# Decay attention: the product across chunks computed head by head in half the array's rows, a pair's heads into two banks

## The chip, the cores and the metric

One core of one Trainium2 chip runs the whole program. The metric is the device time of one execution in microseconds (us), the median over the runs; lower is better. Engines are named as in the profile: PE (TensorE, matmuls), PEld (TensorE's weight loads), DVE (VectorE), ACT (ScalarE), POOL (GpSimd).

## What is computed

The program is a block of four residual layers on x of shape 2 x 1024 x 128: a differential attention, a mixture of experts, an attention with decay, and the mixture of experts again. The change lies in the third alone. Cut to that:

```python
def step(carry, inp):                       # one token
    S, z = carry
    qt, kt, vt, at = inp
    S = at[..., None, None] * S + kt[..., :, None] * vt[..., None, :]
    z = at[..., None] * z + kt
    num = jnp.einsum('bhk,bhkv->bhv', qt, S)
    den = jnp.einsum('bhk,bhk->bh', qt, z) + eps
    return ((S, z), num / den[..., None])
q = _elu_plus_one(q); k = _elu_plus_one(k)  # 16 heads of 64
a = jax.nn.sigmoid(x @ Wa + ba + DECAY_BIAS_SHIFT)
out, = scan(step, ...)
return out @ Wo
```

## The kernel before

`decay_attention` handles the 2048 tokens as 16 chunks (steps t = 0 to 15) of 128 tokens. In a chunk, the recurrence becomes matrix products. Each output has two parts: what comes from within the chunk (scores of queries with keys, weighted by the decay, times the values) and what comes across from earlier chunks (the queries times the state S). Values carry a 65th column of ones (VW = 65), so that the same product gives the numerator and the denominator.

Heads go in pairs. QT holds the queries transposed: for a pair hp, rows 0 to 63 are the first head's 64 dimensions and rows 64 to 127 the second's. S is laid out the same way as [128, 8 pairs, 2, 65], and is block diagonal: rows 0 to 63 have the first head's state in `S[.., hp, 0]` and zeros in `S[.., hp, 1]`, rows 64 to 127 the other way round. One matmul with all 128 rows therefore gives a pair's 130 columns, half of whose terms are zeros.

A step has four slots of four heads each (i = 0 to 3). In `slot`, PE issues three pieces in order:

- `across_chunks` (L1737): two matmuls of 128 rows x 128 weight columns, 130 columns moving, into the bank OX. It waits until the slot before has been combined (`comb_done`), so OX and OI are both free.
- `within_chunk` (L1745): four matmuls, 128 rows, 65 columns moving, into the bank OI. It waits for the weights WB of the slot (`w_done`, from DVE's `weigh`, L2055).
- `scores` of the next slot (L1725): four matmuls of 64 rows, that is, half the array's rows each, 128 columns moving. The two heads of a pair write two different banks of AT.

Between slots PE does other work of the step: `state` (L1764, 128 rows x 64 weight columns), the projections of the next chunk's keys, values and queries (L1655, L1676), transposes (L1692, L1704), and `project_out` (L1711) behind slot 3. The order is written out by hand in `step`, and every engine runs its own fixed list with semaphores between them.

On DVE, `combine` (L2063, L2067) multiplies OX by the decay eL of each head into ox, and adds OI to ox into O. Behind slot 3's combine come `reciprocals` (L2074, L2076) and `weigh` for slot 0 of the next step (L2055). In steps 5, 9 and 13 `mark_experts` (L150 to L155) stands ahead of slot 3's combine. A float32 matmul shows as two matmul instructions and two weight loads in the trace, so a group of x4 is two matmuls of the program.

Of the kernel before, what the change touches and what calls it, by code (L numbers as in the profile page):

```python
# [9 lines left out]
ALU = mybir.AluOpType  # L10
# [3 lines left out]
P = 128  # L14
# [20 lines left out]
def from_(t, lo):  # L35

    return not isinstance(t, int) or t >= lo
# [1467 lines left out]
def decay_attention(nc, X, ident, weights, LR, norm, route):  # L1505
# [3 lines left out]
    VW = DH + 1  # L1509
    EPS, SHIFT = 1e-6, 2.0  # L1510

    with ExitStack() as ctx:
        def sb(name, shape, dt=F32):
            return ctx.enter_context(nc.sbuf_tensor("d_" + name, shape, dt))

        def sem(name):
            return nc.alloc_semaphore("d_" + name)
# [13 lines left out]
        la, L, nL, eL, wk = (sb(n, [P, NT, H]) for n in ("la", "L", "nL", "eL", "wk"))  # L1531
        dec = sb("dec", [P, NT, HP])
        S = sb("S", [P, HP, 2, VW])
# [5 lines left out]
        QT = sb("QT", [P, 2, HP, P])  # L1539
# [6 lines left out]
        ox = sb("ox", [P, 4, VW])  # L1546
# [8 lines left out]
        def psum(name, shape):  # L1555
            return ctx.enter_context(nc.psum_tensor("d_" + name, shape, F32))

        PA, AT = psum("PA", [P, 2, 512]), psum("AT", [P, 2, 512])
        OI, OX = psum("OI", [P, 512]), psum("OX", [P, 512])
# [11 lines left out]

        LR0 = AT[:, 1]
        laB = etmp[:, 2].rearrange("p (h n) -> p h n", n=P)
        first_values = (SU[:], TR[:].rearrange("p j n -> p (j n)"))
        lq_loaded = [sem(f"lq_loaded{b}") for b in range(2)]
        wax_ready, wo_turned, wo_copied, wor_done, lab_ready, rows_done, best_d, lx_ready = map(
# [61 lines left out]
        with nc.Block() as block:  # L1638
# [13 lines left out]
            def _(pe):  # L1652
# [76 lines left out]
                def across_chunks(t, b, i):  # L1729

                    if i or from_(t, 1):
                        pe.wait_ge(comb_done, t * 4 + i)
                    if from_(t, 1) and i % 2 == 0:
                        pe.wait_ge(supd_done, t * 2 + (i // 2 - 1))
                    for j in range(2):
                        hp = 2 * i + j
                        last = nc.tensor.matmul(OX[:, 2 * j * VW:2 * (j + 1) * VW], QT[:, b, hp, :],  # L1737
                                                S[:, hp].rearrange("p h v -> p (h v)"), start=True, stop=True)
                    last.then_inc(inter_done, 1)

                def within_chunk(t, b, i):
# [27 lines left out]
                def slot(t, b, i, last=False):  # L1769
                    across_chunks(t, b, i)  # L1770
                    within_chunk(t, b, i)
                    if i < 3:
                        scores(t, b, i + 1)
                    elif not last:
                        scores(t + 1, 1 - b, 0)
# [41 lines left out]
                for h in range(HG):  # L1817
                    last = nc.tensor.matmul(LR0[:, h * P:(h + 1) * P], laB[:, h], triu[:], start=True, stop=True)
# [3 lines left out]
                for g in range(2):  # L1822
                    last = nc.tensor.transpose(LTP[:, g * P:(g + 1) * P],
                                               L[:, 8 * g:8 * g + 8].rearrange("p t h -> p (t h)"), ident[:])
# [204 lines left out]
            def _(dve):  # L2029
# [28 lines left out]
                def combine(t, b, i):  # L2058
                    dve.wait_ge(intra_done, t * 4 + (i + 1))
                    if i == 0 and from_(t, 2):  # L2060

                        dve.wait_ge(yn_done, t - 1)
                    nc.vector.tensor_tensor(ox[:], OX[:, 0:4 * VW].rearrange("p (h v) -> p h v", v=VW),  # L2063
                                            eL[:, bass.ds(t, 1), 4 * i:4 * i + 4].rearrange("p o h -> p (o h)")
                                            .unsqueeze(2).to_broadcast([P, 4, VW]), ALU.mult).then_inc(ox_ready, 1)
                    dve.wait_ge(ox_ready, t * 4 + (i + 1))
                    nc.vector.tensor_tensor(O[:, b, 4 * i:4 * i + 4].rearrange("p h v -> p (h v)"), OI[:, 0:4 * VW],  # L2067
                                            ox[:].rearrange("p h v -> p (h v)"), ALU.add).then_inc(comb_done, 1)
# [40 lines left out]
                def step(t, b, last=False):  # L2109
                    first = isinstance(t, int) and t == 0  # L2110
                    n, nb = t + 1, 1 - b
                    combine(t, b, 0)
                    weigh(t, 1)
                    if t >= 2:
                        statistics(t - 2)
                    if not first:
                        update(t - 1, 1)
                    if not last:
                        elu_keys(n, nb)
                    combine(t, b, 1)  # L2120
                    weigh(t, 2)
                    update(t, 0)
                    if t >= 2:
                        moments(t - 2)
                        choose(t - 2)
                    combine(t, b, 2)
                    weigh(t, 3)
                    if not last:
                        elu_queries(n, nb)
                    if t >= 2 and (t - 2) % 4 == 3:  # L2130
                        mark_experts(nc, choices, route, t - 5, 4)
                    combine(t, b, 3)
                    reciprocals(t, b)
                    if not last:
                        weigh(n, 0)
                    if not first:
                        add_out(t - 1)
# [52 lines left out]
def program(nc, io, out, upto="all"):  # L2190
    NT = 16
    with ExitStack() as ctx:
# [54 lines left out]
        if upto not in ("attn_a", "ffn1"):  # L2247
            with nc.cleanup_on_exit():
                decay_attention(nc, X, ident, (WQ, WK, WV, WOX, WAX, ba, d_loaded), scratch["lr"], norm,
                                route)  # L2250
# [36 lines left out]
```

## Time and profile before

| | |
|---|---|
| median of 3 runs | 1192.77 us (1192.74 to 1192.81) |
| the profiled execution | 1190.38 us |
| its span, first to last instruction | 1188.6 us |
| the loop over chunks, in the span | about 700 to 1008 us |
| PE busy over the span | 86% |
| DVE, ACT, POOL busy over the span | 63%, 63%, 37% |
| granted TensorE clock, mean | 0.938 |

A share of busy time over the span mixes four layers. For this change only the stretch from about 700 to 1008 us counts, and inside it the starts of PE's groups: a matmul's recorded end is modelled and overlaps the next one, so durations of PE are not added up here; the distance from one start to the next is read instead.

### The profile page before, as it was taken

Reading aid. Unit: us, or ns where it says so; the run is one execution under the profiler, and the core shown is the slowest. Engines: PE = TensorE matmul, PEld = TensorE weight load, DVE = VectorE, ACT = ScalarE, POOL = GpSimd, SP = SyncE. Lnnn points to the kernel's source line nnn. Section 1 sums busy time; section 2 is a strip of 40 time slices with the busy share of each in tenths; the row PEclk is TensorE's granted clock in tenths of the full one; section 3 lists DMA queues with packets and bytes.
Section 4 is the critical chain, followed back from the end, with each engine's and each line's share of the span. In section 5 each row is a group of like instructions: output and inputs, shape, how many; then the busy total and the mean of one; then the engine's idle time right before and its main releaser. Section 6 shows DMA issues by size and latency. Waiting matters only on the chain. (4 is left out here: it accounts for less than half of the span.)

```text
span 1188.6 us, 26075 instructions
## 1 busy us (share of the span) xinstructions
PE 1020.5 (86%) x9820; PEld 701.2 (59%) x9820; DVE 753.2 (63%) x1519; ACT 743.8 (63%) x1496; POOL 437.4 (37%) x580
## 2 busy tenths in 40 slices
PE   6889999999999998468789499999999997488883
PEld 3333333333333345368789467888887876488783
DVE  6799999999999988822223545565666565422223
ACT  4658888888887875344445375766676664445453
POOL 3641222122112222155454034544445443455541
PEclk9889999999999999779999589999999999699997
DMA  2332111111111005231111221111121210111113
GB/s 68 105 110 82 34 51 28 30 43 42 29 29 37 21 2 183 57 113 39 34 37 30 76 72 67 56 53 72 37 73 36 73 37 1 56 36 34 39 34 120
DMA packets 40033, 64.65 MB, mean 54 GB/s; under 512 B 10024, under 2 KB 21032, under 8 KB 37992
## 3 DMA queue, kind: packets, MB, share of 16 engines
q1 hardware_dynamic: 31736, 50.14, 13.5%
q0 software_dynamic: 4992, 10.23, 3.2%
q10 hardware_dynamic: 3184, 2.63, 0.7%
q8 instruction: 81, 1.33, 0.5%
q14 instruction: 40, 0.33, 0.1%
HBM read 47.86 MB, written 14.68 MB: 53 GB/s over the span
## 5 line engine op out<-in xcount | busy, mean ns | idle before, releaser
L890 ACT ACTIVATE PB<-S 128x512 f32<-128x512 f32 x576 | 307.9, 597 | 71.0 <-PE S L696 66.2
L996 DVE TENSOR_REDUCE mx<-S 128x2 f32<-128x1024 f32 (+1 forms) x192 | 207.6, 1128 | 7.6 <-PE S L682 7.6
L958 POOL TENSOR_SCALAR_AFFINE_SELECT PB<-PB 128x512 f32<-128x512 f32 x128 | 79.0, 635 | 306.6 <-ACT PB L890 306.5
L1477 DVE TENSOR_TENSOR m_hs<-m_gs,m_UP 128x512 f32<-128x512 f32 x78 | 53.7, 688 | 211.5 <-ACT m_gs L1368 178.1
L731 PE MATMUL PV<-PB,VP 128*32 128x256 f32 (+2 forms) x2432 | 177.7, 379 | 0.0
L696 PE MATMUL S<-W 50*128 50x512 bf16 (+3 forms) x768 | 123.9, 328 | 4.9 <-ACT PB L890 4.2
L1320 PE MATMUL m_GP<-m_xt,m_wgu 128*128 128x128 f32 x624 | 88.4, 286 | 40.1 <-ACT m_xt L1364 30.7
L1268 POOL DMA_INDIRECT yd_rows<-m_ys,m_target x78 | 76.6, 982 | 116.5 <-DVE m_ys L1484 107.2
L1364 ACT ACTIVATE m_xt<-m_XT 128x128 f32<-128x128 f32 x78 | 21.6, 277 | 143.3 <-PE m_XT L1311 78.6
L1320 PEld LDWEIGHTS m_GP<-m_xt,m_wgu 128*128 128x128 f32 x624 | 78.9, 198 | 45.5 <-issue 45.4
L682 PE MATMUL S<-W 48*128 48x512 bf16 (+3 forms) x640 | 94.3, 326 | 13.2 <-DVE mx L992 4.9
L1262 POOL DMA_INDIRECT m_xs<-xn_rows,m_source x78 | 75.8, 972 | 48.9 <-DVE m_source L1452 25.7
L731 PEld LDWEIGHTS PV<-PB,VP 128*32 128x32 f32 x2432 | 51.6, 108 | 69.1 <-issue 59.4
L682 PEld LDWEIGHTS S<-W 48*128 48x128 bf16 x640 | 26.8, 94 | 107.9 <-issue 43.9
L1320 PE MATMUL m_UP<-m_xt,m_wgu 128*128 128x128 f32 x624 | 88.4, 288 | 0.0
L1329 PE MATMUL m_YP<-W,m_hs 128*128 x624 | 86.0, 283 | 1.2 <-DVE m_ys L1484 1.2
L1374 ACT ACTIVATE m_wgu<-W 128x1024 f32 x78 | 82.5, 1058 | 5.9 <-DVE m_etab L1457 4.9
L986 DVE TENSOR_REDUCE mx<-S 128x8 f32<-128x1024 f32 x64 | 78.3, 1223 | 11.4 <-PE S L675 10.7
L1320 PEld LDWEIGHTS m_UP<-m_xt,m_wgu 128*128 128x128 f32 x624 | 81.7, 204 | 0.0
L1329 PEld LDWEIGHTS m_YP<-W,m_hs 128*128 128x128 f32 x624 | 79.5, 200 | 1.6 <-issue 1.6
L1856 ACT ACTIVATE d_enegs<-d_PA 128x512 f32<-128x512 f32 x64 | 37.8, 590 | 66.2 <-PE d_PA L1655 61.8
L1889 ACT ACTIVATE d_DM<-d_LQ,d_nL 128x128 f32<-128x128 f32 x252 | 78.1, 388 | 0.0
(310 smaller groups left out, 1946.6 us busy)
## 6 DMA issues: line engine op xcount, KB each, us to landing
d_LQ<-l_rows SPq DMA_DIRECT2D x15, 1024.0 KB, 4.7
W<-qk_parts SPq DMA_DIRECT2D x210, 32.0 KB
qk_parts<-OT SPq DMA_DIRECT2D x24, 256.0 KB, 3.0
W<-qk_parts SPq DMA_DIRECT2D x30, 96.0 KB
W<-in_L_ffn_w_gate SPq DMA_DIRECT2D x1, 2048.0 KB, 9.5
W<-in_L_ffn_w_up SPq DMA_DIRECT2D x1, 2048.0 KB, 14.5
xn_rows<-m_XN SPq DMA_DIRECT2D x8, 256.0 KB, 2.3
m_GB<-yd_rows SPq DMA_DIRECT2D x8, 256.0 KB, 5.5
```

The costliest lines, as they stand in the source:

```text
L682: ins = nc.tensor.matmul(S1[:, b, a, 256 * k:256 * k + w], QS[base:base + KR, s, h, qb * P:(qb + 1) * P], KS[base:base + KR, s, h, c * 512 ...
L696: ins = nc.tensor.matmul(S2[:, j % 3, col:end], KS[base:base + KM, s, h, kb * P:(kb + 1) * P], QS[base:base + KM, s, h, q0:q0 + end - col] ...
L731: ins = nc.tensor.matmul(PV[32 * u:32 * u + 32, shift + col:shift + end], VP[:, g, kb, u // 2, :], PB[:, slot, col:end], start=(kb == 0 an ...
L890: nc.scalar.activation(PB[:, j % NPB, :], S2[:, j % 3, :], ACT.Exp, scale=SC).then_inc(exp_done, 1)
L958: nc.gpsimd.affine_select(out=tri, in_=tri, compare_op=ALU.is_ge, fill=0.0, base=0, pattern=[[0, U], [1, P]], channel_multiplier=-1).then_ ...
L986: nc.vector.reduce_max(mx[:, g % 2, 2].rearrange("p a h q -> p (a h) q")[:, :, q:q + 2], S1[:, b].rearrange("p a (h j k) -> p (a h) j k", ...
L996: nc.vector.reduce_max(mx[:, g % 2, c, :, heads[0], qb], S1[:, b, :, 0:w], AX.X)\
L1268: pool.indirect_dma_start(out=YD[:, :], out_offset=bass.IndirectOffsetOnAxis(ap=target[:, s:s + 1], axis=0), in_=ys[:, s % YB], in_offset= ...
L1320: last = nc.tensor.matmul(H[:, s % 2, j * P:(j + 1) * P], wgu[:, s % 2, k, j * P:(j + 1) * P], xt[:, s % 2], start=True, stop=True)
L1329: last = nc.tensor.matmul(YP[:, 0:P], hs[:, s % 2, j * P:(j + 1) * P], WD[:, bass.ds(e, 1), j, :].rearrange("p o d -> p (o d)"), start=(j ...
L1374: nc.scalar.activation(wgu[:, s % 2], W3[:, 0:2 * n].rearrange("p (k e f) -> p k e f", k=2, e=E) [:, :, bass.ds(e, 1), :].rearrange("p k o ...
L1889: last = nc.scalar.activation(DM[:, i, j % 2, j // 2], LQ[:, b, h], ACT.Exp, bias=nL[:, t, h:h + 1])
```

## The change

Each head's product across chunks is now its own matmul with only its 64 rows: four matmuls of 64 rows x 128 weight columns with 65 columns moving take the place of two with 128 rows and 130 columns. The first head of each pair writes columns 0 to 129 of OX, the second writes columns 260 to 389 of OI, which lie behind the 260 columns that `within_chunk` writes. On DVE the multiplication by eL is split into two instructions, one for each bank, each 128 x 130.

```diff
+        across = (OX[:, 0:2 * VW], OI[:, 4 * VW:6 * VW])
...
                     for j in range(2):
                         hp = 2 * i + j
-                        last = nc.tensor.matmul(OX[:, 2 * j * VW:2 * (j + 1) * VW], QT[:, b, hp, :],
-                                                S[:, hp].rearrange("p h v -> p (h v)"), start=True, stop=True)
+                        for a in range(2):
+                            q = slice(64 * a, 64 * a + 64)
+                            last = nc.tensor.matmul(across[a][:, j * VW:(j + 1) * VW], QT[q, b, hp, :], S[q, hp, a],
+                                                    start=True, stop=True)
                     last.then_inc(inter_done, 1)
...
-                    nc.vector.tensor_tensor(ox[:], OX[:, 0:4 * VW].rearrange("p (h v) -> p h v", v=VW),
-                                            eL[:, bass.ds(t, 1), 4 * i:4 * i + 4].rearrange("p o h -> p (o h)")
-                                            .unsqueeze(2).to_broadcast([P, 4, VW]), ALU.mult).then_inc(ox_ready, 1)
+                    for a in range(2):
+                        last = nc.vector.tensor_tensor(ox[:].rearrange("p (j a) v -> p a j v", a=2)[:, a],
+                                                       across[a].rearrange("p (j v) -> p j v", v=VW),
+                                                       eL[:, t, 4 * i:4 * i + 4].rearrange("p (j a) -> p a j", a=2)[:, a]
+                                                       .unsqueeze(2).to_broadcast([P, 2, VW]), ALU.mult)
+                    last.then_inc(ox_ready, 1)
```

PE's list around slot 2 of a step, before (shapes are those of the output; the scores are half-row matmuls though their output has 128 rows):

```order
L1704 MATMUL d_TR<-ident,d_YN 128x128 x4
L1737 MATMUL d_OX<-d_S,d_QT 128x130 x2
L1745 MATMUL d_OI<-d_V,d_WB 128x65 x4
L1725 MATMUL d_AT<-d_QT,d_KT 128x128 x4
L1692 MATMUL d_TR<-ident,d_Kn 128x128 x4
```

The same place with the change:

```order
L1706 MATMUL d_TR<-ident,d_YN 128x128 x4
L1742 MATMUL d_OX<-d_S,d_QT 128x65
L1742 MATMUL d_OI<-d_S,d_QT 128x65
L1742 MATMUL d_OX<-d_S,d_QT 128x65
L1742 MATMUL d_OI<-d_S,d_QT 128x65
L1750 MATMUL d_OI<-d_V,d_WB 128x65 x4
L1727 MATMUL d_AT<-d_QT,d_KT 128x128 x4
L1694 MATMUL d_TR<-ident,d_Kn 128x128 x4
```

Nothing changes its place. The piece across chunks stands between two pieces of 128 rows, the transposes and the products within the chunk, and is itself of 64 rows now.

DVE's list at the end of a step, before (slot 3's combine, the reciprocals, the next step's first weigh):

```order
L2063 TENSOR_TENSOR d_ox<-d_OX,d_eL 128x260
L2067 TENSOR_TENSOR d_O<-d_OI,d_ox 128x260
L2074 TENSOR_SCALAR d_rd<-d_O 128x16
L2076 RECIPROCAL d_rd<-d_rd 128x16
L2055 TENSOR_TENSOR d_WB<-d_AT,d_DM 128x512
```

And with the change:

```order
L2069 TENSOR_TENSOR d_ox<-d_OX,d_eL 128x2x65
L2069 TENSOR_TENSOR d_ox<-d_OI,d_eL 128x2x65
L2075 TENSOR_TENSOR d_O<-d_OI,d_ox 128x260
L2082 TENSOR_SCALAR d_rd<-d_O 128x16
L2084 RECIPROCAL d_rd<-d_rd 128x16
L2057 TENSOR_TENSOR d_WB<-d_AT,d_DM 128x512
```

One instruction more stands ahead of everything that PE waits for there.

## Rows read from the trace of the kernel before

**Rows 1.** Busy time by stretch: microseconds, then each engine's busy time (instructions), granted clock.
```profile
core 0: us, PE busy (x) PEld busy (x) DVE busy (x) ACT busy (x) POOL busy (x), PEclk, DMA share, GB/s
740.00:760.00 20.00, 19.91 (x182) 16.56 (x180) 12.12 (x30) 12.66 (x30) 10.15 (x14) 1.00 0.15 54
840.00:860.00 20.00, 19.91 (x181) 16.47 (x179) 12.38 (x31) 13.62 (x34) 9.14 (x13) 1.00 0.15 54
```

**Rows 2.** PE in order of time, end of step 6 and start of 7: start, length.
```profile
830.21 0.61 PE L1737 MATMUL d_OX<-d_S,d_QT 128*128 128x130 f32 x4
830.66 1.00 PE L1745 MATMUL d_OI<-d_V,d_WB 128*128 128x65 f32 x8
831.59 0.71 PE L1725 MATMUL d_AT<-d_QT,d_KT 64*128 64x128 f32 x8
832.23 2.12 PE L1711 MATMUL d_SU<-d_WOX,d_YTS 128*128 128x136 f32 x16
834.19 0.61 PE L1737 MATMUL d_OX<-d_S,d_QT 128*128 128x130 f32 x4
834.89 1.11 PE L1745 MATMUL d_OI<-d_V,d_WB 128*128 128x65 f32 x8
835.93 0.71 PE L1725 MATMUL d_AT<-d_QT,d_KT 64*128 64x128 f32 x8
```

**Rows 3.** PE, narrow windows: single instructions around the scores between 831.3 and 832.5 us.
```profile
831.38 0.28 PE L1745 MATMUL d_OI<-d_V,d_WB 128*128 128x65 f32 x1
831.59 0.38 PE L1725 MATMUL d_AT<-d_QT,d_KT 64*128 64x128 f32 x2
...
831.80 0.39 PE L1725 MATMUL d_AT<-d_QT,d_KT 64*128 64x128 f32 x4
...
832.02 0.28 PE L1725 MATMUL d_AT<-d_QT,d_KT 64*128 64x128 f32 x2
...
832.45 0.40 PE L1711 MATMUL d_SU<-d_WOX,d_YTS 128*128 128x136 f32 x2
```

**Rows 4.** PE, narrow windows: a change of form absent (830.1), then within_chunk's second instruction twice.
```profile
830.10 0.28 PE L1676 MATMUL d_PA<-d_xc,d_WQ 128*128 128x128 f32 x1
830.21 0.28 PE L1737 MATMUL d_OX<-d_S,d_QT 128*128 128x130 f32 x1
...
830.71 0.39 PE L1745 MATMUL d_OI<-d_V,d_WB 128*128 128x65 f32 x2
...
835.05 0.39 PE L1745 MATMUL d_OI<-d_V,d_WB 128*128 128x65 f32 x2
```

**Rows 5.** Weight loads by form, 720 to 980 us: count, busy us, mean ns.
```profile
L1745 PEld LDWEIGHTS d_OI<-d_V,d_WB 128*128 128x128 f32 x432 | 52.4, 191 | 4.4 <-DVE d_WB L2055 4.4
L1725 PEld LDWEIGHTS d_AT<-d_QT,d_KT 64*128 64x128 f32 x438 | 29.0, 188 | 3.7
L1764 PEld LDWEIGHTS d_SU<-d_V,d_KS 128*64 128x64 f32 x448 | 15.7, 140 | 3.5 <-issue 0.2
```

**Rows 6.** DVE in order of time, end of step 6.
```profile
831.99 0.69 DVE L2033 SCALAR_TENSOR_TENSOR d_QT<-d_PA,d_etmp 128x512 f32<-128x512 f32 x1 [0.87 <-ACT d_etmp L1858]
832.59 0.42 DVE L2063 TENSOR_TENSOR d_ox<-d_OX,d_eL 128x260 f32<-128x260 f32 x1
834.21 0.63 DVE L2055 TENSOR_TENSOR d_WB<-d_AT,d_DM 128x512 f32<-128x512 f32 x1
```

**Rows 7.** DVE by form, 740 to 980 us: mean ns behind the busy time.
```profile
L2063 DVE TENSOR_TENSOR d_ox<-d_OX,d_eL 128x260 f32<-128x260 f32 x51 | 21.6, 424 | 27.6 <-PE d_OI L1745 27.5
L2093 DVE TENSOR_TENSOR X<-X,d_SU 128x128 f32<-128x128 f32 x12 | 3.4, 281 | 0.0
```

**Rows 8.** PE in order of time, first and last plain step boundary, and one behind mark_experts.
```profile
738.77 0.61 PE L1737 MATMUL d_OX<-d_S,d_QT 128*128 128x130 f32 x4
739.47 0.32 PE L1745 MATMUL d_OI<-d_V,d_WB 128*128 128x65 f32 x1
...
987.05 0.61 PE L1737 MATMUL d_OX<-d_S,d_QT 128*128 128x130 f32 x4
987.76 0.32 PE L1745 MATMUL d_OI<-d_V,d_WB 128*128 128x65 f32 x1
...
814.85 0.71 PE L1737 MATMUL d_OX<-d_S,d_QT 128*128 128x130 f32 x4
815.90 0.32 PE L1745 MATMUL d_OI<-d_V,d_WB 128*128 128x65 f32 x1 [0.33 <-DVE d_WB L2055]
```

## The prediction

> **What bounds the kernel now.** I began with busy time by stretch. Within the loop over chunks PE is busy 19.91 of 20 us at the full clock, DVE 12 and ACT 13 [rows 1], so in this stage time is PE's order of work, and an instruction more on PE is paid for unless PE waits there. A busy PE also hides waits, since its ends are modelled. So next I read PE's starts in order of time [rows 2]. A slot goes across (0.45 us to the next start), within (0.93), scores (0.64). At the step boundary the same piece across takes 0.70 (834.19 to 834.89) instead of 0.45: PE waits there for DVE's weigh, which runs from 834.21 for 0.63 [rows 6]. That wait of 0.25 is the only one that recurs in a step.
>
> Third, I read single instructions where PE goes from matmuls of 128 rows to matmuls of 64 rows and back. This is what the change does once more in each slot.
> - In step with itself, PE starts an instruction every 0.11 us: 830.10, then 830.21, from one piece of 128 rows into the next, with nothing lost [rows 4]. Within, with 65 columns, also goes at 0.11: 8 instructions in 0.93, of which 0.21 is the way out [rows 2, 3].
> - Into the half rows: from the last instruction within (831.38) to the first pair of scores (831.59) is 0.21, so 0.10 is lost; to the second pair (831.80) it is again 0.21, another 0.10 lost [rows 3].
> - Out again: from the last pair (832.02) to the output projection (832.23) 0.21, and to its second instruction (832.45) 0.22: 0.10 lost twice [rows 3].
>
> The second loss on either side is a weight load not made ahead. Where PE stood still before within, the second instruction came 0.16 after the first (834.89, 835.05), and 0.05 after it where PE had not stood still (830.66, 830.71) [rows 2, 4].
>
> **The change, part by part.**
>
> *The matmuls themselves.* Two matmuls (4 instructions, 130 columns) become four (8 instructions, 65 columns) in pairs, one pair on each half. The scores show that two halves do run beside each other: their rows come x2 with one start, and pairs advance by 0.11 [rows 3]. But 65 columns in place of 130 save nothing: within has 65 columns too and still goes at 0.11, because each instruction loads 128 weight columns, and a load of 64 rows lasts 188 ns against 191 for 128 rows [rows 5]. So four pairs at 0.11 take the place of four instructions at 0.11: 0.
>
> *The two changes of form in each slot.* Ahead of across stands work of 128 rows in all but a few slots, behind it within. Entry costs 0.10. From its first start to that of within I take 0.16 + 2 x 0.11 + 0.21 = 0.59 (the second instruction as within's after a standstill, since it has 65 columns as well; the way out as that of the scores), against 0.45 now: 0.14. Within then starts without its weight made ahead, and takes 1.04 (834.89 to 835.93) in place of 0.93 [rows 2]: 0.10. Sum 0.34 us a slot. The upper end is the scores' own length, 0.64 in place of 0.59, and 0.40 a slot in all. The lower end is half, 0.17, if what the scores lose is in part theirs and not that of the form. A gain here I exclude unless the loads get shorter (rival A).
>
> For this place the Trainium skill has a rule (TensorEngine Tiling (Array Packing), Key Properties): changing the tiling mode, not only the tile, drains the engine. That speaks against this change. Taken at its word, the next start would come at the recorded end of the last matmul; the rows have it 0.07 earlier, so I take the rows, and the strict reading becomes rival B.
>
> *DVE.* One product of 128x260 (424 ns) becomes two of 128x130. The nearest row is the addition of 128x128 that also reads a bank, 281 ns [rows 7]; two make 0.56, so +0.14 a slot. Bounds: 0 (two halves of the old length) and +0.42 (no shorter than before). In slots 0 to 2 this is covered: DVE has 8 us of 20 idle, and other work of PE stands between a combine and the next across. At the boundary it is not, because combine, reciprocals and weigh are the chain for which PE waits [rows 6]. The waits moved are none; the instruction behind the longer combine is weigh, and within waits for that.
>
> *The sum.* There are 64 slots.
> - Slots 1 and 2 of steps 0 to 14: 30 x 0.34 = 10.2.
> - Slot 3 together with slot 0 of the next step, 14 boundaries from 738.77 to 987.05 [rows 8]. At the 11 plain ones PE comes to across 0.34 + 0.10 later, and across takes 0.59 in place of 0.70, so within starts 0.33 later; DVE would let it start 0.14 later, so PE decides, and the wait of 0.25 is eaten up. Within's 0.10 was already paid there. 11 x 0.33 = 3.6. At the 3 behind mark_experts within waits longer (1.05 us, 814.85 to 815.90), and DVE's 0.14 decides: 0.4.
> - Six slots at the loop's ends, where PE waits for longer chains or stands in half rows already: 0 to 2.0, I take 1.0.
>
> Together 10.2 + 3.6 + 0.4 + 1.0 = 15.2. The profiled execution took 1190.38 and would take 1205.6. The median of the runs is 0.2% above it (1192.77); I add the same 15.2 to it: **1208.0 us**, 1.3% slower. With 0.40 a slot the boundaries cost 0.44 each, the ends 1.5 and the sum is 18.7 (1211.5); with 0.17 a slot they fall to DVE's 0.14, the ends to 0.5, and the sum is 7.6 (1200.4).
>
> **The rivals.**
>
> *A, faster: a half-row load takes half the time.* If the loads of 64 rows let a pair advance in 0.055 (half of 0.11; that a smaller load can be shorter is seen in the state's, with 64 weight columns in 140 ns [rows 5]), and the form changed at no cost, across would shrink from 0.45 to 0.22 in slots 1 and 2: 30 x -0.23 = -6.9. The boundaries would gain nothing, since DVE lets within start there, 14 x 0.14 = +2.0 later; the ends -0.5. Sum -5.4, 1187.4 us. It decides as soon as block, entry and exit take under 0.45 together. Against it: 188 ns a load, pairs of scores at 0.11, and a loss of 0.4 on every way in and out. Chance 0.03. The Trainium skill promises this side (TensorEngine Tiling (Array Packing), Theoretical Speedup): where the contraction is at most 64, tiling gives up to 2x. By it, across would halve as above; no row here shows it for 65 columns with 128 weight columns.
>
> *Same: the change of form is free here*, because it was the scores' semaphores that cost. Then only the boundaries move, +2.0: 1194.8. Against it: across and within wait on semaphores too and lose nothing. Chance 0.03.
>
> *B, slower still: a full drain.* If each start waits for the recorded end, 0.07 more on the way in and out, a slot costs 0.48 and a boundary 0.61: 14.4 + 11 x 0.61 + 0.5 + 1.5 = 23.1, or 1215.9. Chance 0.07.
>
> *C: the halves do not run beside each other,* so the change does not do what it says, for instance because OI is one of the two banks. Then eight instructions at 0.11 make across 1.03, a slot +0.78, a boundary +1.21, and the sum some 42 (1235). Against it: the scores, which are built alike. Chance 0.02.
>
> *Half price* (0.17 a slot, 1200.4): 0.07. The forecast has 0.78.
>
> **How the numbers follow.** The forecast's own range is 1203.5 to 1212. Adding most of B and of the half price gives 1201 to 1216, with under 2 in 10 outside. A measurement can tell about 0.2% (2.4 us) from no change: faster takes A (0.03), same the free change (0.03), and the rest, 0.94, is slower.
>
> **What would show it.** The new line across chunks should come as x8 with 64 rows, pairs 0.11 apart, some 0.6 from its first start to within's; within 1.04 in every slot, not only at boundaries; no wait of within at plain boundaries; the two products on DVE near 0.28 each; the loop some 15 us longer, and nothing else moved. I am wrong if pairs advance by clearly less than 0.11, if the entry comes 0.11 after the piece before it, or if instructions of the two halves start one after the other.

## The result, and the profile after

The change makes the kernel slower. The median of 10 runs is 1205.03 us (1201.92 to 1214.38), against 1192.24 us for 10 runs of the kernel before (1188.95 to 1197.6). The ratio is 1.0116, 95% interval 1.0091 to 1.0140: 1.2% slower, where the forecast had 1.3% and 1208.0 us. The medians lie 12.8 apart; the forecast's sum was 15.2.

A plain step of the changed kernel, read as [rows 2] were: PE in order of time, end of step 6 and start of 7 (start, length; the two halves alternate in the list, so they come as single rows; the first row is from a narrow window, and `...` stands for rows left out).

```profile
839.65 0.28 PE L1678 MATMUL d_PA<-d_xc,d_WQ 128*128 128x128 f32 x1
839.85 0.32 PE L1742 MATMUL d_OX<-d_S,d_QT 64*128 64x65 f32 x1
839.86 0.32 PE L1742 MATMUL d_OI<-d_S,d_QT 64*128 64x65 f32 x1
840.01 0.27 PE L1742 MATMUL d_OX<-d_S,d_QT 64*128 64x65 f32 x1
...
840.12 0.27 PE L1742 MATMUL d_OX<-d_S,d_QT 64*128 64x65 f32 x1
...
840.24 0.27 PE L1742 MATMUL d_OX<-d_S,d_QT 64*128 64x65 f32 x1
...
840.44 1.11 PE L1750 MATMUL d_OI<-d_V,d_WB 128*128 128x65 f32 x8
841.48 0.72 PE L1727 MATMUL d_AT<-d_QT,d_KT 64*128 64x128 f32 x8
842.12 2.12 PE L1713 MATMUL d_SU<-d_WOX,d_YTS 128*128 128x136 f32 x16
844.17 0.32 PE L1742 MATMUL d_OX<-d_S,d_QT 64*128 64x65 f32 x1
...
844.77 1.11 PE L1750 MATMUL d_OI<-d_V,d_WB 128*128 128x65 f32 x8
```

The halves do run beside each other: their starts lie 0.01 apart. The first pair starts 0.20 after the last instruction ahead of it (839.65, 839.85), where instructions of one form follow each other after 0.11: the entry costs 0.10. A pair follows the one before it after 0.11, save the second, which comes after 0.16 (839.85, 840.01). The way out, from the last pair to within, is again 0.20 (840.24, 840.44). From the first pair to within is 0.59 (839.85 to 840.44), against 0.45 before; within now takes 1.04 in slot 3 too (840.44 to 841.48), against 0.93. At the boundary, across starts 2.05 after the output projection (842.12, 844.17), against 1.96 before, and goes on to within in 0.60 without a wait, where it was 0.70 with one [rows 2].

Busy time by stretch, beside [rows 1]: PE is busy without a gap, while PEld and DVE stay nearly as they were.

```profile
core 0: us, PE busy (x) PEld busy (x) DVE busy (x) ACT busy (x) POOL busy (x), PEclk, DMA share, GB/s
740.00:760.00 20.00, 20.00 (x190) 15.94 (x188) 11.91 (x34) 12.65 (x31) 9.14 (x13) 1.00 0.16 58
```

Weight loads of the product across, 740 to 980 us, beside [rows 5] (count, busy us, mean ns):

```profile
L1742 PEld LDWEIGHTS d_OX<-d_S,d_QT 64*128 64x128 f32 x190 | 24.6, 186 | 14.0 <-issue 11.1
```

DVE's two products at the same boundary, beside [rows 6] and [rows 7]:

```profile
841.53 0.69 DVE L2038 SCALAR_TENSOR_TENSOR d_QT<-d_PA,d_etmp 128x512 f32<-128x512 f32 x1 [0.52 <-ACT d_etmp L1863]
842.14 0.28 DVE L2069 TENSOR_TENSOR d_ox<-d_OX,d_eL 128x130 f32<-128x130 f32 x1
842.34 0.28 DVE L2069 TENSOR_TENSOR d_ox<-d_OI,d_eL 128x130 f32<-128x130 f32 x1
842.66 0.43 DVE L2075 TENSOR_TENSOR d_O<-d_OI,d_ox 128x260 f32<-128x260 f32 x1
843.76 0.63 DVE L2060 TENSOR_TENSOR d_WB<-d_AT,d_DM 128x512 f32<-128x512 f32 x1
```

Weigh ends at 844.39, before PE goes on from across to within (844.77): at a plain boundary PE no longer waits for DVE there.

Where the time went in the whole loop is read from the starts of the output projection, sixteen in all; a projection is named here after the step whose output it projects, which it does at the end of the next step. Of the changed kernel (first product across chunks; the projections of steps 0, 6, 7, 13 and 15):

```profile
704.27 0.32 PE L1742 MATMUL d_OX<-d_S,d_QT 64*128 64x65 f32 x1 [1.10 <-ACT d_dec L1947]
...
741.88 0.38 PE L1713 MATMUL d_SU<-d_WOX,d_YTS 128*128 128x136 f32 x1
...
862.13 2.12 PE L1713 MATMUL d_SU<-d_WOX,d_YTS 128*128 128x136 f32 x16
...
882.14 2.12 PE L1713 MATMUL d_SU<-d_WOX,d_YTS 128*128 128x136 f32 x16
...
1002.53 2.12 PE L1713 MATMUL d_SU<-d_WOX,d_YTS 128*128 128x136 f32 x16
...
1023.62 3.97 PE L1713 MATMUL d_SU<-d_WOX,d_YTS 128*128 128x136 f32 x16 [0.73 <-issue]
```

The same places of the kernel before:

```profile
700.69 0.38 PE L1737 MATMUL d_OX<-d_S,d_QT 128*128 128x130 f32 x1 [1.10 <-ACT d_dec L1942]
...
736.81 0.38 PE L1711 MATMUL d_SU<-d_WOX,d_YTS 128*128 128x136 f32 x1
...
851.23 2.12 PE L1711 MATMUL d_SU<-d_WOX,d_YTS 128*128 128x136 f32 x16
...
870.22 2.12 PE L1711 MATMUL d_SU<-d_WOX,d_YTS 128*128 128x136 f32 x16
...
985.10 2.12 PE L1711 MATMUL d_SU<-d_WOX,d_YTS 128*128 128x136 f32 x16
...
1005.53 2.09 PE L1711 MATMUL d_SU<-d_WOX,d_YTS 128*128 128x136 f32 x16 [0.73 <-issue]
```

A plain step went from 18.99 (851.23 to 870.22) to 20.01 (862.13 to 882.14), 1.02 more. The 13 steps from 736.81 to 985.10 took 248.29 and now take 260.65 (741.88 to 1002.53), 12.4 more. Three of these 13 hold a boundary behind `mark_experts`; such a step went from 19.43 (812.80 to 832.23) to 20.18 (821.94 to 842.12), 0.75 more. From the first product across to the last projection's start, the loop grew from 304.84 to 319.35, by 14.5.

The profiled execution of the changed kernel took 1210.65 us, 20.3 above the profiled one of before, which is more than the medians differ by. Of that, 14.5 lies in the loop, about 0.5 of it at a lower clock near its end (last section); 3.6 lies ahead of the loop (700.69, 704.27), where the two kernels are the same; and 1.9 lies in the last output projection, which ran at half the clock (last section). Stretches that the change does not touch thus differ by several us between these two executions, so the parts of the sum are read from the steps in the loop and not from the whole time.

### The profile page after: what moved, and what is told of

The parts are those of the page before. It is cut to its first block and busy times, and to the rows that moved or that the text cites. A ratio compares the mean times of both kernels' runs of the same rounds, so it can differ in the third digit from the quotient of the medians.

```text
span 1208.9 us, 26651 instructions
## 1 busy us (share of the span) xinstructions
PE 1039.5 (86%) x10076; PEld 706.9 (58%) x10076; DVE 756.7 (63%) x1583; ACT 743.9 (62%) x1496; POOL 437.4 (36%) x580
## 5 line engine op out<-in xcount | busy, mean ns | idle before, releaser
L986 DVE TENSOR_REDUCE mx<-S 128x8 f32<-128x1024 f32 x64 | 78.3, 1223 | 11.2 <-PE S L675 10.8
```

The costliest lines, as they stand in the source:

```text
L986: nc.vector.reduce_max(mx[:, g % 2, 2].rearrange("p a h q -> p (a h) q")[:, :, q:q + 2], S1[:, b].rearrange("p a (h j k) -> p (a h) j k", ...
```

## The experiments

Each was timed in five rounds beside the kernel before. Absolute times of the two groups of experiments differ (before had a median of 1169.9 us beside the first four and 1192.6 beside the last two), so ratios are compared, and step lengths from the traces. A plain step here is the distance between the starts of the output projections of steps 6 and 7.

| kernel | ratio to before (95% interval) | a plain step, us |
|---|---|---|
| before | 1 | 18.99 |
| the change | 1.0116 (1.0091 to 1.0140) | 20.01 |
| split products on DVE alone | 1.0004 (0.9978 to 1.0030) | 19.01 |
| all 128 rows for each head | 1.0202 (1.0166 to 1.0237) | 20.42 |
| scores and across share a form | 1.0076 (1.0045 to 1.0108) | 19.46 |
| before, scores of two slots together | 0.9887 (0.9846 to 0.9928) | 18.10 |
| the change, scores of two slots together | 1.0047 (1.0031 to 1.0063) | 19.46 |
| before, one more half-row pair of matmuls | 1.0234 (1.0211 to 1.0258) | 20.90 |

**DVE's part alone.** Before, with the product on DVE split by heads, both halves from OX:

```diff
-                    nc.vector.tensor_tensor(ox[:], OX[:, 0:4 * VW]..., eL..., ALU.mult).then_inc(ox_ready, 1)
+                    for a in range(2):
+                        last = nc.vector.tensor_tensor(ox[:].rearrange("p (j a) v -> p a j v", a=2)[:, a],
+                                                       OX[:, 0:4 * VW].rearrange("p (j a v) -> p a j v", a=2, v=VW)[:, a],
+                                                       eL..., ALU.mult)
+                    last.then_inc(ox_ready, 1)
```

> The kernel before, with only DVE's multiplication by the decay split in two (one per head of a pair, both from OX); PE's matmuls stay as they were. My theory (the loss is PE's changes of form): about +2 us over before (14 boundaries x 0.14), that is 1.000 to 1.003 of before; each of the two products near 0.28 us. Rival (DVE's longer chain causes the loss, through the wait of within at the step boundary): most of the 13 us shows, 1.008 or more.

Nothing that can be measured: 1.0004, and a plain step of 19.01. The rival, a longer DVE chain, falls. The trace shows why it is even less than I had put down. DVE in order of time, at a plain boundary of this kernel:

```profile
839.78 0.69 DVE L2033 SCALAR_TENSOR_TENSOR d_QT<-d_PA,d_etmp 128x512 f32<-128x512 f32 x1 [0.87 <-ACT d_etmp L1858]
840.39 0.48 DVE L2064 TENSOR_TENSOR d_ox<-d_OX,d_eL 128x130 f32<-128x130 f32 x2
840.91 0.43 DVE L2070 TENSOR_TENSOR d_O<-d_OI,d_ox 128x260 f32<-128x260 f32 x1
842.01 0.63 DVE L2055 TENSOR_TENSOR d_WB<-d_AT,d_DM 128x512 f32<-128x512 f32 x1
```

The two products (0.28 each in the changed kernel) overlap and take 0.48 together, 0.06 more than one did (0.42), not 0.14. And weigh starts 2.23 after the queries' last step (839.78, 842.01), against 2.22 before (831.99, 834.21 [rows 6]): even these 0.06 do not reach it. They are swallowed between them, in the first instruction of the reciprocals. In the kernel before, then with the split products:

```profile
833.51 0.49 DVE L2074 TENSOR_SCALAR d_rd<-d_O 128x16 f32<-128x16 f32 x1
```

```profile
841.37 0.43 DVE L2077 TENSOR_SCALAR d_rd<-d_O 128x16 f32<-128x16 f32 x1
```

It starts 0.06 later and takes 0.06 less. Behind `mark_experts` the same instruction takes only 0.17 (803.63), there is nothing to give back, and 0.07 arrives: such a step takes 19.51 against 19.44. What holds the instruction up at plain boundaries the runs do not show. So DVE's chain has some slack there, which the prediction did not see.

**All rows for each head.** The changed kernel without half rows; the added rows of S are the zeros of the other head:

```diff
-                            q = slice(64 * a, 64 * a + 64)
-                            last = nc.tensor.matmul(across[a][:, j * VW:(j + 1) * VW], QT[q, b, hp, :], S[q, hp, a],
+                            last = nc.tensor.matmul(across[a][:, j * VW:(j + 1) * VW], QT[:, b, hp, :], S[:, hp, a],
```

> The changed kernel with each head's matmul over all 128 rows (the other head's rows of S are zeros), 65 columns, same banks, same DVE: no change of form, no two halves beside each other. My theory (a matmul of 65 columns costs its weight load, 0.11): across takes 0.90 in place of 0.45, sum 30 x 0.45 + 11 x 0.55 + 2 = +21.5 over before, near 1214, 1.018 of before, slower than the change by 8 to 9 us. Rival (columns moved set the time, 0.055 for 65): across stays at 0.45, some +2, 1.002 of before.

A plain step took 20.42, 1.43 more than before, against 1.45 by my rates (2 x 0.45 for slots 1 and 2, 0.55 at the boundary). The eight instructions go at 0.11 each, in twos at 837.61, 837.83 and 838.05:

```profile
837.61 0.39 PE L1741 MATMUL d_OI<-d_S,d_QT 128*128 128x65 f32 x2
837.83 0.39 PE L1741 MATMUL d_OX<-d_S,d_QT 128*128 128x65 f32 x2
838.05 0.39 PE L1741 MATMUL d_OI<-d_S,d_QT 128*128 128x65 f32 x2
```

So 65 columns cost what 130 do, as long as 128 weight columns are loaded for them. That the weight columns set this pace, and not a fixed price of an instruction, is borne out by the state product in the kernel before, which also moves 65 columns but loads 64 weight columns (narrow windows; the count falls by the instructions that started between the two rows):

```profile
836.80 0.46 PE L1764 MATMUL d_SU<-d_V,d_KS 128*64 128x65 f32 x10
...
836.91 0.34 PE L1764 MATMUL d_SU<-d_V,d_KS 128*64 128x65 f32 x6
```

Four instructions start in 0.11, two pairs, where a pair of half rows with 128 weight columns takes 0.11 by itself. The half rows do give back what splitting costs, but no more than that.

**A shared form.** In slots 1 and 2 of the changed kernel, the next slot's scores go directly ahead of the product across:

```diff
                 def slot(t, b, i, last=False):
+                    if i in (1, 2):
+                        scores(t, b, i + 1)
                     across_chunks(t, b, i)
                     within_chunk(t, b, i)
-                    if i < 3:
-                        scores(t, b, i + 1)
+                    if i == 0:
+                        scores(t, b, 1)
```

> The changed kernel, with the scores of the next slot put directly ahead of the product across chunks in slots 1 and 2, so that both half-row pieces share one entry and one exit. Slot 1 loses one change of form of four (the state behind it is a form of its own), slot 2 two of four. My theory (each change costs about 0.2): -0.57 a step, 15 steps, -8.6 us from the change, near 1196.5, 1.004 of before. Rival (the half-row matmuls themselves or their writes into two banks are slow): the time of the change, 1.011.

The step lost 0.55 (20.01 to 19.46; 0.57 expected). The ratio of 1.0076 is above the 1.004 forecast, which lies just outside the interval. Over the 13 steps the trace gives back 7.1 of the 8.6 us expected for 15. At the loop's end some is lost again: in the last step nothing stands between within of slot 2 and the product across of slot 3 any more, and PE waits 1.12 there for DVE (the row below), against 0.47 in the changed kernel. What else keeps the ratio above 1.004 was not traced.

```profile
999.82 0.32 PE L1742 MATMUL d_OX<-d_S,d_QT 64*128 64x65 f32 x1 [1.12 <-DVE d_O L2079]
```

**Two slots' scores together, on both kernels.** The same edit on each: the scores of slots 2 and 3 behind slot 1, and those of the next step's slots 0 and 1 behind slot 3, the second of the two in the free columns of AT's banks; `weigh` waits for both, and the scores of slots 1 and 3 no longer wait for `w_done`.

```diff
-                    if i < 3:
-                        scores(t, b, i + 1)
-                    elif not last:
-                        scores(t + 1, 1 - b, 0)
+                    if i == 1:
+                        scores(t, b, 2)
+                        scores(t, b, 3)
+                    elif i == 3 and not last:
+                        scores(t + 1, 1 - b, 0)
+                        scores(t + 1, 1 - b, 1)
...
-                    dve.wait_ge(at_done, t * 4 + (i + 1))
+                    dve.wait_ge(at_done, t * 4 + (i + 2 - i % 2))
```

> The kernel before (130 columns, 128 rows), with the scores of two slots issued together (behind slots 1 and 3, the second in the free half of AT's banks): fewer changes of form, the same matmuls, in another order. My theory: slot 0 saves one change and slot 2 two, 0.55 a step, and at the boundary the second scores fill PE's wait of 0.25; -0.8 to -1.0 a step, -12 to -14 us, near 1179, 0.989 of before. Rival (the losses belong to the scores' waits or loads, not to the changes): 1.000.

> The changed kernel with the scores of two slots issued together, as in the run on the kernel before. My theory: the changes of form simply add up, so the same 0.55 a step goes as in slots 0 and 2 there (a step of 19.46 in place of 20.01), with no wait left at a plain boundary to fill; some 8 us under the change, 1.005 to 1.007 of before, and still slower than before by two changes in each slot. Rival (once forms change more seldom, the half-row product pays for itself): at or under the kernel before with two scores, 0.989.

On the kernel before, a step fell to 18.10 and the time to 0.989: faster than both kernels, with the same matmuls in another order. PE at a boundary of this one:

```profile
846.47 1.16 PE L1725 MATMUL d_AT<-d_QT,d_KT 64*128 64x128 f32 x16
847.56 2.12 PE L1711 MATMUL d_SU<-d_WOX,d_YTS 128*128 128x136 f32 x16
849.52 0.61 PE L1737 MATMUL d_OX<-d_S,d_QT 128*128 128x130 f32 x4
849.97 1.00 PE L1745 MATMUL d_OI<-d_V,d_WB 128*128 128x65 f32 x8
850.90 0.69 PE L1764 MATMUL d_SU<-d_V,d_KS 128*64 128x65 f32 x16
```

Two slots' scores take 1.09 (846.47 to 847.56), where one took 0.64 twice; across runs to within in 0.45 at the boundary (0.70 before), so the wait for DVE is filled as well, and within takes 0.93 there in place of 1.04. These two make 0.36 of the 0.89 a step. On the changed kernel, which has no such wait, the same edit takes off the other part alone: 0.55 a step (19.46), as expected. That leaves it at 1.0047, slower than before. The product in half rows does not pay for itself there either.

**The price by itself.** Before, with one more pair of half-row matmuls in each slot, written where nobody reads:

```diff
+                    for a, bank in enumerate((OX, OI)):
+                        q = slice(64 * a, 64 * a + 64)
+                        nc.tensor.matmul(bank[:, 4 * VW:5 * VW], QT[q, b, 2 * i, :], S[q, 2 * i, a], start=True, stop=True)
                     for j in range(2):
                         hp = 2 * i + j
```

> The kernel before with two half-row matmuls more (2 pairs in the trace, one head of each half, 65 columns) ahead of each product across chunks, into columns of OX and OI that nobody reads: the price of two changes of form measured by itself. My theory: entry 0.10 + 0.16 to the second pair + 0.20 to the way out + 0.10 for the late weights of the product across = 0.56 a slot, so a plain step gets 1.7 to 2.0 longer (21 us). Rival (no price for the form): 2 pairs at 0.11 = 0.22 a slot, at most 0.6 a step after the wait at the boundary is filled.

```profile
841.39 0.32 PE L1737 MATMUL d_OX<-d_S,d_QT 64*128 64x65 f32 x1
...
841.55 0.27 PE L1737 MATMUL d_OX<-d_S,d_QT 64*128 64x65 f32 x1
...
841.76 0.71 PE L1740 MATMUL d_OX<-d_S,d_QT 128*128 128x130 f32 x4
842.31 1.00 PE L1748 MATMUL d_OI<-d_V,d_WB 128*128 128x65 f32 x8
```

From the first pair of instructions to the product across is 0.37 (841.39, 841.76), and that then takes 0.55 (to 842.31) instead of 0.45. The step got 1.91 longer (20.90), inside the 1.7 to 2.0; at 0.11 a pair it would have been 0.6 at most. The price belongs to the way into half rows and out: here nothing else was changed, neither the product across nor DVE.

## Why the prediction came out as it did

- **What bounds the loop**: as read. PE's order is time; what was added there outside a wait came out in the step.
- **The matmuls themselves, 0**: right. Pairs at 0.11 took the place of instructions at 0.11, with loads of 186 ns. The run with all rows excludes the other reading, that moving columns set the time, and the state product, at two pairs in 0.11 with 64 weight columns, a fixed price for each instruction.
- **Two changes of form, 0.34 a slot**: right. Entry 0.10, across 0.59, within 1.04; a plain step +1.02 against 2 x 0.34 + 0.33 = 1.01. The 13 steps came to 12.4 against 26 x 0.34 + 10 x 0.33 + 3 x 0.14 = 12.6. Rival B, a start only at the recorded end of the matmul before, would have made across 0.66 and is excluded by 0.59.
- **The wait at the boundary, eaten up**: right at plain boundaries (0.70 to 0.60 from across to within, with no wait left). That DVE would let within start 0.14 later there was not right, but PE came later still, so it did not matter.
- **DVE, +0.14 a slot**: wrong in size, and in where it arrives. Two instructions in a row overlap: 0.06, and at plain boundaries the reciprocals' slack takes even that. At the three boundaries behind `mark_experts` I had it decide. It does, with 0.07 in place of 0.14, so this 0.4 of the sum was 0.2. The rivals that put 0.14 on all 14 boundaries (2.0) had too much by it: the split products alone show 0.07 on three.
- **The ends, 1.0**: too large, as far as one execution of each can tell. The loop outside the 13 steps grew by 14.5 - 12.4 = 2.1. Slots 1 and 2 of steps 0 and 1 explain 4 x 0.34 = 1.4 and the 14th boundary 0.3, both in other terms of the sum. Some 0.4 is left, and the lower clock ahead of the last projection cost as much (1.85 from the last transposes to it, 1021.77 to 1023.62, against 1.39, 1004.14 to 1005.53). So next to nothing is left for the six slots. Their size stays open within 1 us: up to the projection of step 0 the split products alone, with PE's list as before, took 1.3 more than the kernel before (37.46, 36.12), in a stretch where the granted clock fell in both.
- **"Nothing else moved"**: this did not hold in the profiled execution. The last output projection took 3.97 in place of 2.09 because of the clock. That is no work of this change: the kernel before shows it too with two slots' scores together, and with one more pair. The 3.6 us ahead of the loop lie in instructions that are the same in both kernels; what made them longer in that one execution was not followed up.
- **The number**: the sum of 15.2 was some 1 us too large for the loop, by DVE and the ends. The medians' 12.8 has an interval of 10.8 to 16.7 (the ratio's, on 1192.24), so that 1208.0 fell so near 1205.03 says little about the single terms; the steps in the traces do.

By the rule of the Trainium skill that I set against the rows (TensorEngine Tiling (Array Packing), Key Properties: a new tiling mode drains the engine), the trace agrees that each change costs. The measured size is 0.10 on the way in or out and 0.05 to 0.10 for the weights that come late, less than a wait for the recorded end (a start 0.20 after that of an instruction recorded with 0.28). The up to 2x that the Trainium skill gives on the same page, section Theoretical Speedup, shows here only against the run with all rows: there eight instructions with 65 columns go at 0.11 each, in half rows two go in 0.11. Against the wide form with 130 columns there is no gain, as that takes 0.11 for both heads too.

## What to carry to other kernels

Count the changes of array form in PE's order before splitting a matmul into half rows: here one way in and out cost 0.34 us, the price of three full matmul instructions, and the split saved nothing because the weight load (128 columns) already set the pace of the wide form. If some work needs half rows, put it together; gathering the scores of two slots gained 1.1%, some six tenths of it from fewer changes and the rest from a filled wait, while the change, one more visit per slot, lost 1.2%. And an added instruction in the chain that PE waits for costs what it adds to the chain, which can be far less than its own length, and a later instruction of the chain can take up the rest: look for one whose length varies.

## What the runs showed of the hardware that was not expected

The granted clock fell near the loop's end in some executions. Busy time by stretch, the changed kernel, around its last output projection (1023.6 to 1027.2), and the kernel before at the same place:

```profile
1017.00:1023.60 6.60, 3.58 (x24) 2.75 (x23) 2.41 (x12) 1.25 (x3) 1.90 (x1) 0.83 0.01 1
1023.60:1027.20 3.60, 3.58 (x16) 3.60 (x16) 0.00 (x0) 1.53 (x2) 0.00 (x0) 0.50 0.00 0
```

```profile
1000.00:1005.50 5.50, 2.56 (x19) 1.88 (x17) 1.82 (x10) 1.24 (x3) 1.90 (x1) 1.00 0.00 1
1005.50:1007.40 1.90, 1.87 (x16) 1.90 (x16) 0.00 (x0) 1.54 (x2) 0.00 (x0) 1.00 0.00 0
```

In both, PE had stood idle for about half of the stretch ahead of it, mostly waiting for POOL and ACT. In the changed kernel the clock fell within that stretch (0.83 on average) and was then granted at 0.50 (1.2 GHz), and the same 16 instructions took 3.97 in place of 2.09. The kernel before with two slots' scores together, the fastest here, shows it too. In the changed kernel with two slots' scores together it is the projection ahead of the last that took longer, and the last ran in 2.09:

```profile
977.33 3.97 PE L1711 MATMUL d_SU<-d_WOX,d_YTS 128*128 128x136 f32 x16 [0.73 <-issue]
```

```profile
1002.40 3.94 PE L1713 MATMUL d_SU<-d_WOX,d_YTS 128*128 128x136 f32 x16
...
1009.33 2.09 PE L1713 MATMUL d_SU<-d_WOX,d_YTS 128*128 128x136 f32 x16 [0.73 <-issue]
```

Ahead of their last projections the kernel before and its run with two slots' scores together have the same work (PE busy 3.63 and 3.62 of 6.60 us), and the clock fell in one and not in the other. The last projection took 3.97 in five of the eight profiled executions, two of them of variants of the kernel before. So 1.9 us come and go there between executions, whatever the change. The clock fell at the loop's start as well: in the kernel before it was granted at 0.72 on average from 718.75 to 724.77, ahead of the stretches of [rows 1].
